# Attention scores computed twice, with the maxima subtracted by a matmul, in place of transposing the probabilities

**Profiler page.** How to read it: one execution, slowest core, us unless ns; L and a number is a source line. 1 busy time by engine, 2 the same in 40 slices (tenths; PEclk the granted TensorE clock), 3 DMA queues, 4 the chain that set the end, 5 groups by cost and what they waited for, 6 DMA issues and landing times.

```text
span 161.5 us, 2215 instructions
## 1 busy us (share of the span) xinstructions
PE 142.9 (89%) x752; PEld 106.2 (66%) x752; DVE 114.2 (71%) x243; ACT 84.0 (52%) x147; POOL 90.6 (56%) x84
## 2 busy tenths in 40 slices
PE   5949969997978999999949984999999999999991
PEld 5623436465565767888828863788888888878861
DVE  6888998997999498587996598355557555665711
ACT  3242999897924468455336351255554554445501
POOL 3689999992620059920993452345566456555500
PEclk9996999999999999999999999699999999999999
DMA  4799400000000000000000000000000110000002
GB/s 128 199 355 406 180 2 4 0 0 4 2 0 0 2 0 4 0 0 0 2 0 4 0 0 0 0 0 0 0 4 0 32 32 0 2 0 4 0 0 65
DMA packets 4779, 5.79 MB, mean 36 GB/s; under 512 B 928, under 2 KB 3360, under 8 KB 4768
## 3 DMA queue, kind: packets, MB, share of 16 engines
q1 hardware_dynamic: 4608, 5.52, 10.1%
q10 hardware_dynamic: 160, 0.13, 0.3%
HBM read 5.12 MB, written 0.52 MB: 35 GB/s over the span
## 4 chain that ended last, share of the span: by engine, by line
PE 65%; DVE 14%; ACT 10%; issue 6%; POOL 3%; DVEq 0%; POOLq 0%; ACTq 0%
PE banks L841 18%; PE banks L814 10%; PE banks L815 10%; PE banks L816 10%; PE banks L786 4%; ACT probsT L360 3%; DVE xn L477 3%; PE banks L735 2%; ACT probs L351 2%; ACT w_hi L367 2%; PE banks L661 2%; DVE rden L504 2%; DVE h L613 2%; DVE h L605 1%; DVE x_lo L530 1%
## 5 line engine op out<-in xcount | busy, mean ns | idle before, releaser
L328 POOL TENSOR_TENSOR h_lo<-h,h_hi 128x512 fp32r<-128x512 f32 x42 | 53.8, 1295 | 46.1 <-ACT h_hi L411 46.1
L605 DVE TENSOR_TENSOR h<-banks,silu 128x512 f32<-128x512 f32 x44 | 30.3, 690 | 33.7 <-PE banks L816 32.3
L407 ACT ACTIVATE silu<-banks 128x512 f32<-128x512 f32 x44 | 26.3, 598 | 46.1 <-PE banks L816 45.9
L814 PE MATMUL banks<-x_hi,w_hi 128*128 128x512 f32 x88 | 35.5, 404 | 1.8 <-DVE x_lo L530 0.9
L815 PE MATMUL banks<-x_hi,w_lo 128*128 128x512 f32 x88 | 35.1, 399 | 0.0
L816 PE MATMUL banks<-x_lo,w_hi 128*128 128x512 f32 x88 | 35.0, 397 | 0.0
L613 DVE TENSOR_TENSOR h<-h,banks 128x512 f32<-128x512 f32 x44 | 29.4, 678 | 0.0
L411 ACT CAST h_hi<-h 128x512 fp32r<-128x512 f32 x44 | 26.6, 611 | 1.1 <-DVE h L613 1.0
L814 PEld LDWEIGHTS banks<-x_hi,w_hi 128*128 128x128 f32 x88 | 16.7, 190 | 6.6 <-issue 1.3
L296 POOL TENSOR_TENSOR w_lo<-w_raw,w_hi 128x768 fp32r<-128x768 f32 x11 | 19.7, 1820 | 1.5 <-DVE xn L477 1.2
L816 PEld LDWEIGHTS banks<-x_lo,w_hi 128*128 128x128 f32 x88 | 16.8, 191 | 3.9
(11 more groups left out here) (95 smaller groups left out, 167.3 us busy)
## 6 DMA issues: line engine op xcount, KB each, us to landing
w_raw<-experts_w SPq DMA_DIRECT2D x11, 384.0 KB, 7.4
out<-x SPq DMA_DIRECT2D x4, 128.0 KB, 1.9
x<-x SPq DMA_DIRECT2D x2, 128.0 KB, 2.6
x<-x SPq DMA_DIRECT2D x1, 256.0 KB, 3.4
ctxT_sb<-ctxT ACTq DMA_DIRECT2D x1, 64.0 KB, 2.8
wkv<-wkvT ACTq DMA_DIRECT2D x1, 64.0 KB, 3.5
wq<-wqT SPq DMA_DIRECT2D x1, 64.0 KB, 3.2
wo<-woT SPq DMA_DIRECT2D x1, 64.0 KB, 3.6
```

What stands on the lines that cost most here:

```text
L328: pool.tensor_tensor(h_lo[:, slot(n)], h[:, slot(n)], f32(h_hi[:, slot(n)]), ALU.subtract).then_inc(lo_ready, 1)
L407: act.activation(silu[:, n % GU_SETS], banks[:, GU_BANK + 2 * (n % GU_SETS)], ACT.Silu).then_inc(silu_ready, 1)
L605: dve.tensor_tensor(h[:, slot(n)], banks[:, GU_BANK + 2 * (n % GU_SETS) + 1], silu[:, n % GU_SETS], ALU.mult).then_inc(h_ready, 1)
L814: pe.matmul(dst, w_hi[:, c, m], rhs_hi, start=True, stop=False)
```

**Starting point.**

- time, median of 3: 161.69 us
- the profiled execution: 163.19 us
- its span, first to last instruction: 161.5 us
- mean granted TensorE clock, share of full: 0.979

**Task.**

```python
def attn(x, z, Wq, Wkv, Wo):
    Q = (x @ Wq.T).reshape(B, xN, 16, 8)
    KV = (z @ Wkv.T).reshape(B, zN, 2, 16, 8)
    K, V = KV[:, :, 0], KV[:, :, 1]
    attn = jax.nn.softmax(jnp.einsum('bqhd,bkhd->bhqk', Q, K) * 8 ** (-0.5), axis=-1)
    O = jnp.einsum('bhqk,bkhd->bqhd', attn, V).reshape(B, xN, 128)
    return O @ Wo.T

def ffn(x, switch_w, switch_b, gate_w, up_w, down_w):
    logits = x.reshape(-1, 128) @ switch_w.T + switch_b
    topw, sel = jax.lax.top_k(logits, 2)
    we = jnp.sum(jax.nn.one_hot(sel, 8) * jax.nn.softmax(topw)[:, :, None], axis=1)
    h = silu(einsum('td,efd->tef', xf, gate_w)) * einsum('td,efd->tef', xf, up_w)
    return einsum('ted,te->td', einsum('tef,edf->ted', h, down_w), we)

x = x + jnp.tanh(g_xattn[0]) * attn(layernorm(x), ctx, Wq, Wkv, Wo)
x = x + jnp.tanh(g_ffn[0]) * ffn(layernorm(x), switch_w, switch_b, gate_w, up_w, down_w)
```

**Modification.** The scores are computed a second time, with keys on partitions (t_scores), so the exponential's result already lies as weighted_values needs it, and neither the probabilities' transposes nor their copies are there any more. The first scores now serve the maxima alone. These are transposed (maxT_), negated while they are copied (maxT_copy), and added to the second scores by matmuls with a matrix of zeros and ones (head_sel), which spreads each head's maximum over its keys. The second scores are products of 32 rows each, four of them in four banks beside one another. The order of the work on TensorE and VectorE is changed with it, the experts' weights are split at other places in ScalarE's list, and the banks are given out anew. The diff is cut to its core.

```diff
-            def exps(j):
-                act.wait_ge(scores_shifted, j + 1)
-                tile = probs[:, j % PROB_SLOTS].rearrange("p h k -> p (h k)")
-                act.activation(tile, tile, ACT.Exp).then_inc(probs_ready, 1)
-
-            def probsT_copy(j):
-                b, t = divmod(j, T)
-                for n in range(PT_PARTS):
-                    m = PT_PARTS * j + n
-                    act.wait_ge(pT_done, m + 1)
-                    if t == 0 and n == 0 and b >= 2:
-                        act.wait_ge(pv_done, b - 1)
-                    act.copy(probsT[:, b % 2, n * PER_BANK:(n + 1) * PER_BANK, t * P:(t + 1) * P],
-                             banks[:, PT_BANK + m % PT_BANKS].rearrange("p (j n) -> p j n", n=P)).then_inc(pT_copied, 1)
+            def maxT_copy(b):
+                act.wait_ge(maxT_done, b + 1)
+                act.activation(minus_maxT[:], banks[:, MAX_BANK, 0:TOK], ACT.Copy, scale=-1.0).then_inc(maxT_copied, 1)
+
+            def exps(b):
+
+                if b >= 2:
+                    act.wait_ge(pv_done, b - 1)
+                for q in range(Q):
+                    act.wait_ge(t_scores_done, Q * b + q + 1)
+                    act.activation(probsT[:, b % 2, 2 * q:2 * q + 2].rearrange("p j n -> p (j n)"), banks[:, T_SCORES[q]], ACT.Exp).then_inc(probs_ready, 1)
...
+            queries_copy(2)
             hi_weights(1)
-            for j in range(NT + PT_LAG - 1):
-                if j < NT:
-                    exps(j)
-                if j == 0:
-                    queries_copy(2)
-                if j >= PT_LAG - 1:
-                    probsT_copy(j - PT_LAG + 1)
-                for n in range(2 + 4 * j // 3, min(2 + 4 * (j + 1) // 3, LOADS)):
+            for b in range(NB):
+                maxT_copy(b)
+                for n in range(2 + 9 * b // NB, 2 + 9 * (b + 1) // NB):
                     hi_weights(n)
+                exps(b)
...
-            def shift(j):
-
-                dve.wait_ge(scores_done, j + 1)
-                if j >= PROB_SLOTS:
-                    dve.wait_ge(pT_done, PT_PARTS * (j - PROB_SLOTS + 1))
-                at = SCORES + HALVES * (j % 2)
-                scores = banks[:, at:at + HALVES].rearrange("p s (h k) -> p (s h) k", k=KEYS)
-                dve.tensor_reduce(row_max[:, j % 2], scores, AX.X, ALU.max).then_inc(max_ready, 1)
-                dve.wait_ge(max_ready, j + 1)
-                dve.tensor_tensor(probs[:, j % PROB_SLOTS], scores, row_max[:, j % 2].unsqueeze(2).to_broadcast([P, H, KEYS]),
-                                  ALU.subtract).then_inc(scores_shifted, 1)
+            def maxima(j):
+
+                b, t = divmod(j, T)
+                if b >= 2:
+                    dve.wait_ge(maxT_done, b - 1)
+                for s in range(HALVES):
+                    dve.wait_ge(scores_done, j + 1)
+                    scores = banks[:, SCORES + (HALVES * j + s) % S_BANKS].rearrange("p (q h k) -> p q h k", h=PER_Q, k=KEYS)
+                    dve.tensor_reduce(row_max[:, b % 2, t, s * Q // HALVES:(s + 1) * Q // HALVES, 0:PER_Q], scores, AX.X, ALU.max).then_inc(max_ready, 1)
...
+            dve.tensor_reduce(head_of_row[:], ident[:].rearrange("p (q c) -> p c q", q=Q)[:, 0:PER_Q], AX.X, ALU.max).then_inc(row_head_ready, 1)
...
+            dve.tensor_copy(head_sel[:], head_of_row[:].unsqueeze(2).to_broadcast([P, PER_Q, KEYS])).then_inc(head_sel_ready, 1)
+            dve.wait_ge(max_cleared, 1)
             for j in range(NT):
-                shift(j)
-                b, odd = divmod(j - PT_LAG - T, T)
-                if b >= 0 and odd == 0:
-                    heads(b)
+                maxima(j)
+                if j % T == 0 and j // T >= 2:
+                    heads(j // T - 2)
...
-                if j < 2:
-                    pe.wait_ge((k_copied, v_copied)[j], 1)
-                else:
-                    pe.wait_ge(scores_shifted, j - 1)
+                if j == 1:
+                    pe.wait_ge(v_copied, 1)
+                if j >= 1:
+                    pe.wait_ge(max_ready, HALVES * j - 1)
                 for s in range(HALVES):
                     rows = slice(s * P // HALVES, (s + 1) * P // HALVES)
-                    mm = pe.matmul(banks[:, SCORES + HALVES * (j % 2) + s], qT[rows, j * P:(j + 1) * P],
+                    mm = pe.matmul(banks[:, SCORES + (HALVES * j + s) % S_BANKS], qT[rows, j * P:(j + 1) * P],
                                    k_blk[rows, b].rearrange("p h k -> p (h k)"), start=True, stop=True)
                 mm.then_inc(scores_done, 1)
 
-            def probsT_(j):
-                if j == 0:
+            def maxT_(b):
+
+                if b == 0:
                     pe.wait_ge(q_copied, 2)
-                pe.wait_ge(probs_ready, j + 1)
-                flat = probs[:, j % PROB_SLOTS].rearrange("p h k -> p (h k)")
-                for n in range(PT_PARTS):
-                    m = PT_PARTS * j + n
-                    if m >= PT_BANKS:
-                        pe.wait_ge(pT_copied, m - PT_BANKS + 1)
-                    for i in range(PER_BANK):
-                        pair = n * PER_BANK + i
-                        mm = pe.transpose(banks[:, PT_BANK + m % PT_BANKS, i * P:(i + 1) * P], flat[:, pair * P:(pair + 1) * P], ident[:])
-                    mm.then_inc(pT_done, 1)
+                elif b >= 2:
+                    pe.wait_ge(heads_ready, b - 1)
+                pe.wait_ge(max_ready, HALVES * T * (b + 1))
+                for t in range(T):
+                    mm = pe.transpose(banks[:, MAX_BANK, t * P:(t + 1) * P], row_max[:, b % 2, t].rearrange("p q c -> p (q c)"), ident[:])
+                mm.then_inc(maxT_done, 1)
+
+            def t_scores(b):
+
+                if b == 0:
+                    pe.wait_ge(head_sel_ready, 1)
+                    pe.wait_ge(q_copied, 3)
+                else:
+                    pe.wait_ge(probs_ready, Q * b)
+                pe.wait_ge(maxT_copied, b + 1)
+                for u in range(2):
+                    for q in range(Q):
+                        rows = slice(q * P // Q, (q + 1) * P // Q)
+                        at = q % (Q // HALVES) * PER_Q + 2 * u
+                        pe.matmul(banks[:, T_SCORES[q], u * TOK:(u + 1) * TOK], k_blk[rows, b, at:at + 2].rearrange("p h k -> p (h k)"),
+                                  qT[rows, b * TOK:(b + 1) * TOK], start=True, stop=False)
+                    for q in range(Q):
+                        rows = slice(q * P // Q, (q + 1) * P // Q)
+                        mm = pe.matmul(banks[:, T_SCORES[q], u * TOK:(u + 1) * TOK], head_sel[rows, 2 * u:2 * u + 2].rearrange("p h k -> p (h k)"),
+                                       minus_maxT[rows], start=False, stop=True)
+                        if u == 1:
+                            mm.then_inc(t_scores_done, 1)
...
-                    pe.wait_ge(q_copied, 3)
-                elif b < NB - 1:
-                    pe.wait_ge(heads_ready, b)
-                else:
-                    pe.wait_ge(x1_ready, 1)
                 pe.wait_ge(vblk_ready, 2 * (b + 1))
-                pe.wait_ge(pT_copied, PT_PARTS * T * (b + 1))
+                pe.wait_ge(probs_ready, Q * (b + 1))
...
             xnT_(0)
             values()
             queries(0)
-            for j in range(NT):
-                scores(j)
-                if j == 0:
-                    xnT_(1)
-                    xnT_(2)
-                elif j == 1:
-                    queries(1)
-                    queries(2)
-                b, odd = divmod(j - PT_LAG - T, T)
-                if b >= 0 and odd == 0:
-                    weighted_values(b)
-                if j >= PT_LAG:
-                    probsT_(j - PT_LAG)
-            project(0)
-            for j in range(NT, NT + PT_LAG):
-                b, odd = divmod(j - PT_LAG - T, T)
-                if odd == 0:
-                    weighted_values(b)
-                probsT_(j - PT_LAG)
+            scores(0)
+            xnT_(1)
+            xnT_(2)
+            scores(1)
+            queries(1)
+            queries(2)
+            for b in range(NB):
+                if b < NB - 1:
+                    scores(T * b + 2)
+                maxT_(b)
+                if b < NB - 1:
+                    scores(T * b + 3)
+                else:
+                    project(0)
+                t_scores(b)
+                if b > 0:
+                    weighted_values(b - 1)
             x2T_(0)
...
+                if n == 0:
+                    pe.wait_ge(probs_ready, Q * NB)
+                if n == 1:
+                    pe.wait_ge(heads_ready, NB - 1)
```

More of the change, by code:

```diff
@@ L19 @@
 LOAD = 2
-PT_LAG = 2
-PROB_SLOTS = 4
 WARM_UP = 16
-PT_BANKS = 3
+S_BANKS = 3
 def build(nc, x, ctxT, wqT, wkvT, woT, g_attn, g_ffn, switchT, switch_b, experts_w, out, FF):
@@ L45, in build @@
     Q = 4
-    PER_BANK = 512 // P
-    PT_PARTS = PAIRS // PER_BANK
+    PER_Q = H // Q
```

(41 more changed lines are left out.)

**After the run.** Slower: a run takes 7.9% more time than it did.

| | before | after |
|---|---|---|
| time, median | 162.49 us (161.45 to 163.72, 4 runs) | 175.01 us (173.97 to 175.82, 4 runs) |
| ratio | | 1.0792, 95% interval 1.0719 to 1.0866 |
| span of the profiled execution | 161.5 us | 172.7 us |
| mean granted TensorE clock | 0.979 | 0.948 |
| residual addition starts | 37.00 us | 47.71 us |

The change makes the kernel slower by 7.9%. Ratios are of undisturbed executions alone, so they can differ a little from the ratio of two medians.

What follows compares the result with a forecast made beforehand. It took VectorE to bound the kernel before from 15 to 47 us, TensorE from 48 us. The loop moves the residual from 37.00 to near 43.4, 6.4 us later: 168.1; about 1 us for slow scores gives 169.0 us, range 164.5 to 174.0.

Steps and rivals of the forecast that it cites:

- the new order closes a loop between TensorE and VectorE: First batches, ahead of the residual: nothing overlaps between weighted values 0 and 1, 10.1 us where VectorE's saturated batch took 7.1.
- The freed VectorE work: Eight subtractions, 9.8 us, go; if the loop is partly hidden, residual some 3 us forward, 158.5 us; faster by over 2%: 0.08.
- The loop's parts: Between weighted values 0 and 1: heads 2.2, half maxima 0.65 twice, scores 1.1 twice, second scores 2.2, weighted values 1.9, handoffs 0.3.
- The forecast's 38.2 us for the end of weighted values 1: End of the loop; then heads 2.2, last maxima 1.3, transposes and projection 1.5 put the residual near 43.4, 6.4 us later.
- The second scores, taken at 2.2 us: TensorE, per batch: 16 products of 32 rows replace 16 transposes, about 2.2 us, near the weighted values' 1.93.
- the last term of the sum, "about 1 us more" for the clock: TensorE idles 3 to 4 us twice; scores after such a gap have taken 2.08 instead of 1.13 us: 168.1 becomes 169.
- weighted values 0 end at 28.3 us: Ahead of the loop: walking the new order through, weighted values 0 end near 28.3 us.
- the rest of the kernel only shifts: From the residual on: everything shifts with the residual's 6.4 us, giving 168.1 us; from 48 us TensorE sets the pace, unchanged.
- the start of the sum: Kernel before: residual addition at 37.00 us, from which the 6.4 us shift to near 43.4 was taken, giving 168.1 us.

**Why the direction was right and the size was not.**

The forecast was 169.0 us, 164.5 to 174.0, slower than before; measured were 175.01, 6.0 us more. The way was right, the size was not.

**The main cause was named rightly: the new order closes a loop between TensorE and VectorE.** The weighted values of a batch stand behind the next batch's second scores; VectorE's heads wait for them and stand ahead of the maximum that lets the next first scores start. Nothing in that turn overlaps, and it took 11.5 us in the profiled execution. With VectorE's heads placed one tile later, and nothing else changed, the kernel took 168.27 us (1.043 of the kernel before); with TensorE's weighted values ahead of the second scores, 166.63 (1.0202); with both, 165.14 (1.0216), where the changed kernel unaltered took 174.36 (1.077) and the kernel before 161.72, all on one chip. So 9.2 of 12.6 us come back by moving entries of two lists, with every arithmetic instruction kept, and by the ratios the move on TensorE alone brings as much as both. This includes the clock that the loop's idle stretches cost.

**The freed VectorE work brought nothing.** The eight subtractions, 9.8 us, did go, as forecast. Their time turned into waits: 10.5 us before the reciprocals and 8.0 before the maxima, for TensorE, where the kernel before had 0.7 and 0.8.

**The loop's parts were sized well at full clock.** Forecast were 10.1 us from weighted values 0 to weighted values 1. With TensorE's idle stretches filled by transposes of the identity, so that the clock stayed at 1.00, it took 9.9 us, and from the end of weighted values 0 to the residual 14.9 us against 15.1 forecast (28.3 to 43.4). The forecast's 38.2 us for the end of weighted values 1 is a slip: 28.3 and 10.1 make 38.4, from which its 43.4 follows. The second scores, taken at 2.2 us from the weighted values' 1.93, took 1.94.

The Trainium skill, in "TensorEngine Tiling (Array Packing)", section "Available Configurations", lists four tiles side by side for products of 32 rows and 128 columns; the trace agrees, sixteen such products having passed in 1.94 us, as the weighted values' sixteen did in 1.91.

**The step that failed is the last term of the sum, "about 1 us more" for the clock.** TensorE at the lower of its two levels (1.2 GHz, a granted clock of 0.50) was charged for one run of first scores. Measured, it costs 2.3 us between weighted values 0 and the residual, and 2.7 us of time: 171.7 us with the idle stretches filled, 174.36 unaltered. It hits several products in a row. In the profiled execution that was scores 2.08 in place of 1.14 us, second scores 2.58 in place of 1.94, the maxima's transposes 0.63 in place of 0.44, and the projection 1.92, where it took 1.08 before. The case it was sized from said as much: the scores of 2.08 us in the old trace stood in a stretch of 3.2 us, all at the lower clock or nearly so, behind an idle stretch of 2.03 us and not of 3 to 4. From that trace (columns: stretch, length, busy us of PE, PEld, DVE, ACT and POOL, then the clock):

```profile
11.80:15.00 3.20, 3.19 (x9) 1.36 (x10) 2.45 (x5) 0.59 (x1) 3.20 (x7) 0.52 1.02 396
```

With 2.7 us in place of 1, the forecast would have been 170.7 us, so this term alone doesn't close the gap.

**And the clock was not that of the kernel before ahead of the loop, either.** The forecast had weighted values 0 end at 28.3 us, by the clock that the old trace shows. In the profiled execution they ended at 30.23, as the clock stayed at 0.50 from 12 to 18 us and the queries took 2.93 us where they had taken 1.56. In the unaltered kernel's second trace, the clock was back at 15 us, the queries took 1.56 us, and weighted values 0 ended at 28.62. That execution lost it later: its clock was 0.92 from 76 to 120 us, against 0.96 in the profiled one, and from the experts' first matmul to its end it took 117.6 us where the kernel before took 115.6. That the rest of the kernel only shifts was off by 0.5 us in one execution and 2 in the other.

On this the Trainium skill, in "TensorE: Matmul & The Clock Gate", section "What's actually happening", says that the monitor of TensorE's activity runs freely and isn't restarted with the kernel, so that the point of change moves from run to run. By that rule, the two traces of one kernel could differ as they do, and a forecast has to carry a spread for it. No run sets that starting point, so what moved the clock here stays open.

**Where the 6.0 us lie.** Along the profiled execution, 1.9 us lie ahead of the end of weighted values 0 (30.23 in place of 28.3), 1.4 from there to the residual (17.5 us in place of 15.1 and the 1 charged), and 0.5 from the experts' first matmul to the end. Another 1.5 come from the start of the sum: the positions were read from an execution of the kernel before that took 163.19 us and had a granted clock of 0.979, and their shift was added to the median of 161.69. The last 0.6 are the profiled execution's own distance, at 174.37 us, from the median of 175.01.

**The added work is the smaller rest.** With both reorderings the kernel is still 2.2% slower than before (ratio 1.0216). Leaving out the matmuls that subtract the maxima as well gave a ratio of 1.0071, 163.85 us: 1.3 to 2.3 us for them. What remains, about 1 us, has a candidate in the trace with both reorderings (the exponentials of the last batch, 42.21 to 44.27 us, now hold up the second norm's copy) but was not separated.

**What to carry to other kernels.**

A change that takes work from the busiest engine has to be judged by the lists' order first: write down the steps from one batch's product to the next batch's, and see whether each stands behind the other's result. Here one turn took 11.5 us, though TensorE, the busiest in it, had 6.4 us of work there at full clock (8.0 us at the clock it was granted), and moving two entries took 9 us off. Where such a loop leaves TensorE idle, for 3.0 and 3.5 us here, charge the lower clock to a run of matmuls on the path, not to the first alone (the mean clock was 0.60 over 4.2 us and 0.57 over 6.7 us behind the two), and widen the range for its place in the rest of the kernel.

**What the runs showed of the hardware.**

In the second trace of the changed kernel, the granted clock of TensorE fell behind an idle stretch of 2.98 us that came after 9 us of nearly full work (1.00 from 28.66 to 31.64 us, 0.60 over the next 4.23), and again in and behind one of 3.5 us (0.84 in it, 0.57 over the next 6.7). With 26 and 32 transposes in those stretches it was 1.00 throughout. The fall doesn't come at a fixed place: in the first trace the scores right behind the first idle stretch (33.21 us) still took 1.13 us, and the clock was 0.53 only from 35.2 to 38.8 us. With the heads one tile later, TensorE's longest wait there was 2.3 us, and the clock was 1.00 from 20 to 50 us; in the prologue of the kernel before it fell behind 3.8 us in which TensorE worked for 1.5 (0.52 over the next 3.2).

Products of 32 rows, four in four banks side by side, cost each what products of 32 columns did: a group of sixteen (32 records in the trace, two for each product) took 1.94 us, the weighted values' sixteen 1.91.

A subtraction of 128 x 512 on VectorE took 2.18 us while GpSimd was at its own subtraction of the experts' weights, and 1.24 us in the second trace of the changed kernel, where the two overlapped for only the first 0.7 us. In all eight traces it ended 0.54 to 0.56 us behind the end of GpSimd's, whenever it had started. From that second trace, GpSimd and then VectorE:

```profile
50.45 3.61 POOL L298 TENSOR_TENSOR w_lo<-w_raw,w_hi 128x768 fp32r<-128x768 f32 x2 [1.23 <-DVE xn L474]
```

```profile
53.38 1.24 DVE L525 TENSOR_TENSOR x_lo<-xnT,x_hi 128x512 fp32r<-128x512 f32 x1
```
